# A decoder layer's token loop: another order of work, and the self-attention's value and output weights multiplied into one matrix on chip

## The diff under test

- The summed output weights are multiplied into the value weights once, ahead of the loop: `wu_s = Wv @ wosum` (256 x 256), by a transpose of `wv_s`, two matmuls and a copy; `bv @ wosum` goes into `bo_s`. In a pass, `u1 = xn1 @ wu_s` replaces v1, and `p1T * u1` replaces the two matmuls through oT1. p1 is transposed as it is; the division by its row sum moves into the residual add.
- Cross-attention values come from one matmul per tile with the tokens in order, instead of two with doubled columns; ctxV is loaded once instead of twice, and vblk is written by four copies instead of two.
- Order on VectorE: both halves of the maxima follow the first residual add; the statistics of the second and third norm, the residual add of the cross-attention, and the search for the best experts come behind them; xn2 is finished right after the keys' rotation, ahead of the copy of xn3T. Each norm has its own `st`.
- Order on TensorE: the first half of the cross-attention output comes ahead of the shared expert's first matmuls, which wait for one half of the probabilities instead of both; the slot counts go to B7 instead of B5.
- Order on ScalarE: the xn2T copy comes ahead of the exp of self-attention; the third norm's rsqrt ahead of the second's.
- Some extra waits (`past_wait`) are left out; sg and saT lie in `prob`.

```diff
 # TensorE
+            def next_u(t):
+                for h in range(C2):
+                    last = pe.matmul(B4[:, D:2 * D], xn1T[:, h * P:h * P + P], wu_s[:, h, :], start=h == 0, stop=h == 1)
+                last.then_inc(S["u_done"], 1)
+            def first_u():
+                pe.wait_ge(S["fold_step"], 2)
+                pe.wait_ge(S["wosum_done"], 1)
+                for h in range(C2):
+                    pe.matmul(SB[0][:, D * h:D * h + D], wvT[:, h * P:h * P + P], wosum[:], start=True, stop=True)
+                pe.matmul(SB[1][:, 0:D], bv_s[:].to_broadcast([P, P]), wosum[:], start=True, stop=True).then_inc(S["fold_step"], 1)
+                pe.wait_ge(S["fold_step"], 4)
+                next_u(0)
             def next_qkv(t):
...
-                for h in range(C2):
-                    last = pe.matmul(B4[:, 2 * P:3 * P], xn1T[:, h * P:h * P + P], wv_s[:, h, :], start=h == 0, stop=h == 1)
-                last.then_inc(S["qkv1_done"], 1)
+                if first(t):
+                    last.then_inc(S["qkv1_done"], 1)
+                    transpose2(SB[2], wv_s[:].rearrange("p c n -> p (c n)")).then_inc(S["fold_step"], 1)
+                else:
+                    next_u(t)
...
-                if early(n) is not None:
-                    pe.wait_ge(S["prob_done"], 2 * c + 2)
-                    shared_up(early(n))
...
                     av(0)
+                if early(n) is not None:
+                    pe.wait_ge(S["prob_done"], 2 * c + 1)
+                    shared_up(early(n))
...
-                    pe.transpose(B5[:, 0:P], p1n[:], ident[:]).then_inc(S["p1Tp_done"], 1)
+                    pe.transpose(B5[:, 0:P], p1[:], ident[:]).then_inc(S["p1Tp_done"], 1)
...
-                    pe.matmul(B5[:, 0:P], v1[:], p1T[:], start=True, stop=True).then_inc(S["oT1_done"], 1)
-                    pe.wait_ge(S["oT1_ev"], a + 1)
-                    pe.matmul(B7[:, 0:D], oT1[:], wosum[:], start=True, stop=True).then_inc(S["pr1_done"], 1)
+                    pe.matmul(B7[:, 0:D], p1T[:], u1[:], start=True, stop=True).then_inc(S["pr1_done"], 1)
...
-                    for s_ in range(2):
-                        last = pe.matmul(B5[:, D * s_:D * s_ + D], ctxV[:, s_, :, :].rearrange("c h k -> c (h k)"),
-                                         xwv_s[:], start=True, stop=True)
+                    pe.matmul(B5[:, 0:D], ctxV[:], xwv_s[:], start=True, stop=True).then_inc(S["v_done"], 1)
 # ScalarE
+            def next_u(t):
+                act.wait_ge(S["u_done"], t + 1)
+                act.activation(u1[:], B4[:, D:2 * D], ACT.Copy).then_inc(S["u_ev"], 1)
...
-                    act.wait_ge(S["oT1_done"], a + 1)
-                    act.activation(oT1[:], B5[:, 0:P], ACT.Identity, bias=bv_s[:]).then_inc(S["oT1_ev"], 1)
+                    if first(a):
+                        act.wait_ge(S["fold_step"], 3)
+                        act.activation(wu_s[:].rearrange("p c n -> p (c n)"), SB[0][:], ACT.Copy).then_inc(S["fold_step"], 1)
+                        next_u(0)
...
-                if live(0):
-                    rsqrt(1, a)
                 if live(2):
                     rsqrt(2, c)
+                if live(0):
+                    rsqrt(1, a)
                 if more(n):
                     next_xn1T(n + 1)
 # VectorE
-                    dve.tensor_scalar(p1n[:], p1[:], rsum1[:], None, ALU.mult).then_inc(S["p1n_done"], 1)
...
-                    dve.tensor_tensor(tile_of(xres, a), B7[:, 0:D], xbo[:], op=ALU.add).then_inc(S["x1_done"], 1)
-                    ln_stats(1, a)
+                    dve.scalar_tensor_tensor(tile_of(xres, a), B7[:, 0:D], rsum1[:], xbo[:], ALU.mult, ALU.add) \
+                        .then_inc(S["x1_done"], 1)
+                if live(1):
+                    maxima(b, 0)
                 if early(n) is not None:
                     shared_sum(early(n))
                 if live(1):
-                    maxima(b, 0)
+                    maxima(b, 1)
                 if live(2):
                     dve.tensor_tensor(tile_of(xres, c), B6[:, 0:D], xbout1[:], op=ALU.add).then_inc(S["x2_done"], 1)
-                (best experts, statistics of norm 3, maxima(b, 1) stood here)
+                (mstack, statistics of norms 3 and 2, best experts follow here)
...
                 if live(0):
+                    ln_step1(1, a)
                     dve.wait_ge(S["kp_done"], a + 1)
+                    ln_step2(1, a)
                     rope(B7, kr, ks, a, "ks_done")
                     ln_step3(1, a)
+                    ln_step4(1, a, xn2, "xn2_done")
                 if live(2):
                     dve.tensor_copy(xn3T[:], B6[:, 0:D]).then_inc(S["xn3T_ev"], 1)
...
-                if live(0):
-                    ln_step4(1, a, xn2, "xn2_done")
```

More of the change, by code:

```diff
@@ L116, in decoder_kernel @@
         ctxK = sb("ctxK", [P, P])
-        ctxV = sb("ctxV", [P, 2, 2, SEQ])
-        st = sb("st", [P, 6])
+        ctxV = sb("ctxV", [P, P])
+        st = [sb(f"st{k}", [P, 6]) for k in range(3)]
         ln = [(sb(f"mv{k}", [P, 2]), sb(f"lnv{k}", [P, 1]), sb(f"rs{k}", [P, 1]), sb(f"nt{k}", [P, 2]),
@@ L125, in decoder_kernel @@
         vT1 = sb("vT1", [P, P])
-        v1 = sb("v1", [P, P])
+        u1 = sb("u1", [P, D])
+        wvT = sb("wvT", [P, D])
+        wu_s = sb("wu_s", [P, C2, D])
         mx1 = sb("mx1", [P, 1])
@@ L340, in step @@
                         sp.wait_ge(S["v_done"], n - 1)
-                    for hp in range(2):
-                        sp.dma_start(ctxV[:, :, hp, :], ctxT[:, bass.ds((n - 1) * P, P)].rearrange("c (s k) -> c s k", s=2)) \
-                            .then_inc(S["ctxV_in"], 16)
+                    sp.dma_start(ctxV[:], ctxT[:, bass.ds((n - 1) * P, P)]).then_inc(S["ctxV_in"], 16)
                 if n == 1:
@@ L433, in next_xbo @@
                 pool.tensor_tensor(xbo[:], tile_of(xres, t), bo_s[:], op=ALU.add).then_inc(S["xbo_done"], 1)
+            pool.wait_ge(S["bo2_done"], 1)
             next_xbo(0)
@@ L441, in step @@
                     pool.tensor_copy(tile_of(xn3T_all, d), xn3T[:]).then_inc(S["xn3T_kept"], 1)
-                    held, away = hold(pool, d + 1), hold(pool, d * 16 * TOPK, 1)
-                    past_wait(pool)
-                    pool.wait_ge(S["xn3_done"], held)
+                    pool.wait_ge(S["xn3_done"], d + 1)
                     if not first(d):
-                        pool.wait_ge(S["scattered"], away)
+                        pool.wait_ge(S["scattered"], d * 16 * TOPK)
                     pool.tensor_copy(xrow[:, 0:D], xn3[:]).then_inc(S["row_done"], 1)
@@ L458, in step @@
                 if live(3):
[L460 to L465, removed]
+                    pool.wait_ge(S["row_done"], d + 1)
+                    pool.wait_ge(S["tok_done"], d + 1)
+                    pool.wait_ge(S["cw_done"], d + 1)
+                    pool.wait_ge(S["slots_done"], d + 1)
                     for k in range(TOPK):
@@ L521, in next_xn1T @@
                 act.activation(xn1T[:], B4[:, 0:D], ACT.Copy).then_inc(S["xn1T_ev"], 1)
+            def next_u(t):
+                act.wait_ge(S["u_done"], t + 1)
+                act.activation(u1[:], B4[:, D:2 * D], ACT.Copy).then_inc(S["u_ev"], 1)
             def next_qkv(t):
-                act.wait_ge(S["qkv1_done"], t + 1)
+                if first(t):
+                    act.wait_ge(S["qkv1_done"], 1)
+                else:
+                    act.wait_ge(S["u_done"], t + 1)
                 act.activation(kT1[:], B4[:, 0:P], ACT.Identity, bias=bk_s[:]).then_inc(S["kT1_ev"], 1)
                 act.activation(vT1[:], B4[:, P:2 * P], ACT.Identity, bias=bv_s[:]).then_inc(S["vT1_ev"], 1)
-                act.activation(v1[:], B4[:, 2 * P:3 * P], ACT.Copy).then_inc(S["v1_ev"], 1)
+                if first(t):
+                    act.wait_ge(S["fold_step"], 1)
+                    act.activation(wvT[:], SB[2][:, 0:D], ACT.Copy).then_inc(S["fold_step"], 1)
+                else:
+                    next_u(t)
             rsqrt(0, 0)
@@ L557, in step @@
                     probabilities(c, 1)
+                if live(1):
+                    act.wait_ge(S["xn2Tp_done"], b + 1)
+                    act.activation(xn2T[:], B6[:, 0:D], ACT.Copy).then_inc(S["xn2T_ev"], 1)
                 if live(0):
@@ L563, in step @@
                             if not first(a):
-                                act.wait_ge(S["p1n_done"], a)
+                                act.wait_ge(S["rsum1_done"], a)
+                                act.wait_ge(S["p1Tp_done"], a)
                         act.activation(p1[r, r], B5[r, r], ACT.Exp, bias=nmx1[r, :], scale=ASCALE,
@@ L611, in step @@
                     act.preload_act_table_set("natural_log_exp_and_others")
+                if live(2):
+                    rsqrt(2, c)
                 if live(0):
                     rsqrt(1, a)
-                if live(2):
-                    rsqrt(2, c)
                 if more(n):
@@ L621, in step @@
```

(123 more changed lines are left out.)

28 lines of the change are left out of this document (9 added, 19 removed).

## The program it belongs to

```python
# x: 32 sequences x 64 tokens x 256
x = x + self_attention(layernorm(x))     # values act as queries too; one key/value head, 16 equal outputs
x = x + cross_attention(layernorm(x), ctx, pos)   # 32 heads of 8, rotary positions
x = x + ffn(layernorm(x))                # 16 routed experts, 4 per token, and a shared expert

def self_attention(q):
    k = q @ Wk + bk;  v = q @ Wv + bv              # 128 wide
    attn = softmax(v @ k.T / 128)                  # in a sequence of 64
    out = attn @ v                                 # the same for 16 heads
    return concat(16 * [out]) @ Wo + bo            # = out @ (sum over heads of Wo) + bo
```

## Where the time went without the edit

| what | value |
|---|---|
| time, median of 3 | 686.13 us (682.53 to 687.56) |
| profiled execution, time / span | 679.99 us / 678.1 us |
| busy share of the span: TensorE, VectorE, ScalarE, GpSimd | 81%, 53%, 38%, 41% |
| chain that ended last: TensorE, VectorE, ScalarE, issue | 63%, 10%, 7%, 7% |
| maxima of the scores, L975 | 32 instructions, mean 1,200 ns |
| TensorE busy in 220 to 260 us (granted clock 1.00) | 34.67 of 40 us |
| VectorE, ScalarE busy in the same stretch | 31.52, 18.69 of 40 us |

### Profiler output for the unedited kernel

The page is one execution under the profiler, slowest core; times in us unless marked ns, Lnnn a source line. Parts: engine busy times, 40 slices in busy tenths (PEclk is TensorE's granted clock), DMA queues, the critical chain, the costliest instruction groups (busy, mean ns, idle before and its releaser), DMA issues.

```text
span 678.1 us, 18080 instructions
## 1 busy us (share of the span) xinstructions
PE 546.6 (81%) x6298; PEld 431.6 (64%) x6299; DVE 357.8 (53%) x1306; ACT 256.6 (38%) x707; POOL 275.9 (41%) x274
## 2 busy tenths in 40 slices
PE   2068889888898898887787878769999999999950
PEld 1056778777777777775666767546666666666730
DVE  4545756787767877687777354212233322333225
ACT  2354324644455445544324430223333333333310
POOL 1412213524354344534434322134555555555640
PEclk9569888999999999999989687989999999999975
DMA  8520220222123221222334001475656665656549
GB/s 263 181 82 15 61 60 35 95 70 87 47 83 93 62 84 45 94 78 78 94 96 148 35 26 49 130 133 91 104 96 97 101 102 100 96 96 104 96 81 337
DMA packets 63413, 64.86 MB, mean 96 GB/s; under 512 B 16240, under 2 KB 57456, under 8 KB 63216
## 3 DMA queue, kind: packets, MB, share of 16 engines
q1 hardware_dynamic: 48608, 43.55, 21.5%
q0 software_dynamic: 14448, 19.31, 17.6%
q10 hardware_dynamic: 288, 1.05, 0.5%
HBM read 35.66 MB, written 28.23 MB: 94 GB/s over the span
## 4 chain that ended last, share of the span: by engine, by line
PE 63%; DVE 10%; issue 7%; ACT 7%; SPq 6%; DMA 5%; POOL 1%; DVEq 0%; POOLq 0%; ACTq 0%
PE scores L1352 12%; PE scores L1361 12%; PE scores L1145 6%; PE bank L1209 5%; PE scores L1099 5%; PE bank L1085 5%; DVE mS L975 4%; PE bank L1073 3%; ACT probT L544 3%; PE bank L1133 2%; PE scores L1368 2%; PE bank L1155 2%; PE scores L1123 2%; DMA gate_s<-in_gate 1%; PE bank L1227 1%
## 5 line engine op out<-in xcount | busy, mean ns | idle before, releaser
L1352 PE MATMUL scores<-up_s,xn1T 128*128 x316 | 106.9, 461 | 0.7 <-ACT xn1T L647 0.7
L467 POOL DMA_INDIRECT routed<-xrow,sloti x64 | 63.5, 992 | 77.8 <-DVE sloti L814 63.2
L1361 PE MATMUL scores<-down_s,xn2T 88*128 x316 | 90.4, 409 | 2.6 <-DVE cosT L1041 1.8
L492 POOL DMA_INDIRECT acc<-cosT,sinT x40 | 62.4, 1560 | 73.0 <-DVE cosT L1041 60.7
L451 POOL TENSOR_TENSOR kT<-kr,ks 128x256 f32<-128x256 f32 x16 | 11.6, 726 | 166.9 <-DVE ks L982 166.9
L492 POOL DMA_INDIRECT acc<-cosT,probT x39 | 60.7, 1555 | 43.0 <-DVE cosT L1041 32.3
L1361 PEld LDWEIGHTS scores<-down_s,xn2T 88*128 88x128 f32 x316 | 54.3, 191 | 22.0 <-issue 16.1
L1352 PEld LDWEIGHTS scores<-up_s,xn1T 128*128 128x128 f32 x316 | 54.0, 191 | 17.8 <-issue 1.2
L1145 PE MATMUL scores<-xn3T_all,sup_s 128*128 128x128 f32 x384 | 53.8, 302 | 11.9 <-DVE saT L822 7.0
L1145 PEld LDWEIGHTS scores<-xn3T_all,sup_s 128*128 128x128 f32 x384 | 50.4, 214 | 13.8 <-DVE saT L822 7.4
L655 ACT ACTIVATE xn2T<-scores 88x256 f32<-88x256 f32 x79 | 30.0, 380 | 74.4 <-PE scores L1368 74.4
(11 more groups left out here) (208 smaller groups left out, 1126.6 us busy)
## 6 DMA issues: line engine op xcount, KB each, us to landing
up_s<-in_upw SPq DMA_DIRECT2D x16, 352.0 KB
sinT<-routed SPq DMA_DIRECT2D x40, 136.5 KB, 2.5
probT<-routed SPq DMA_DIRECT2D x39, 136.5 KB, 2.5
acc<-zeros SPq DMA_DIRECT2D x34, 128.0 KB
down_s<-in_downw SPq DMA_DIRECT2D x16, 176.0 KB
routed<-pad SPq DMA_DIRECT2D x17, 136.5 KB
ctxV<-in_ctxT SPq DMA_DIRECT2D x32, 64.0 KB, 2.2
xn3T_all<-acc SPq DMA_DIRECT2D x4, 512.0 KB, 6.3
```

Source lines behind the costliest of these rows:

```text
L467: pool.indirect_dma_start(routed, bass.IndirectOffsetOnAxis(ap=sloti[:, k:k + 1], axis=0), xrow[:], None).then_inc(S["scattered"], 16)
L492: pool.indirect_dma_start(acc[k % 2], bass.IndirectOffsetOnAxis(ap=xg[k][:, D:D + 1].bitcast(I32), axis=0), y[k], None, compute_op=ALU.add ...
L1352: last = pe.matmul(SB[0][:, 0:2 * INTER], xgT[:, h * P:h * P + P], up_s[:, bass.ds(e, 1), h, :].rearrange("p a n -> p (a n)"), start=h == ...
L1361: last = pe.matmul(SB[1][:, 0:D], aT[:, h, :], down_s[:, bass.ds(e, 1), h, :].rearrange("p a n -> p (a n)"), start=h == 0, stop=h == 1)
```

## Forecast, written ahead of the run

No engine was taken as full in the token loop: TensorE's fixed order halts where it crosses VectorE or ScalarE chains. 686 - 13 (shared-work passes) - 8 (passes without) - 2 (thin passes) + 4 (start) = 667 us, range 655 to 683.

## Measured

Change in run time: +1.5%.

The changed kernel took 688.47 us (median of 15 runs, 685.95 to 691.17), the kernel before 684.54 us in the same series; the ratio is 1.015, 95% interval 1.0119 to 1.0181. The profiled execution has a span of 686.4 us against 678.1 us. The ratio compares with the faster runs of the kernel before, near 678 us, since its 15 runs spread from 672.17 to 690.90 us; the two medians alone give 1.006. Either way the kernel did not become faster.

What follows compares the result with a forecast made beforehand.

Steps and rivals of the forecast that it cites:

- 13 us of gain in ten passes with the shared expert's work: Token-loop passes that include shared-expert work: net gain of about 1.3 us each, 13 us over ten passes.
- 8 us of gain in the passes without: Passes without shared work, 19.53 us each through VectorE: same moves and xn2 ahead of xn3T copy save about 2 us each.
- 2 us of loss in the start and the thin passes together: Start of the kernel charged 4 us; thin first and last passes expected to give back perhaps 2 us.
- about 1.3 us of gain per pass with shared work: Net of gains and costs in one shared-work pass, which took 21.62 us before the change.
- a product and an eviction off the path: Value product (0.43 us) and its eviction (about 0.45 with gaps) leave the path in each pass: 0.87 us gained.
- maxima moved together: Between first maximum and turned scores (3.53 us), statistics, residual add and index search move behind: 0.7 us gained.
- a wider u1: New product u1 on TensorE is twice as wide as v1: costs about 0.4 us per pass.
- later statistics: Second norm's statistics come so late that ScalarE's copy of the next xn1T waits: costs some 0.5 us per pass.
- the maxima and statistics: Before the turned scores: 0.7 us from work moved behind, plus about 0.5 for statistics no longer preceding the first maximum.
- a late copy of the next xn1T: ScalarE's copy in each shared-work pass waits some 0.5 us for the second norm's late statistics.
- charged 4 us for the fold: At the start, first residual add (37.07 us before) waits for the fold, a wide copy and first u1: 4 us lost.
- The way to the other side that was named: Late second-norm statistics hold ScalarE's queue; next tile's keys, values, u1 come 2 us later per pass: near 697 us; slower 0.09.

## Review

### Why the prediction was wrong

The prediction was 667 us (655 to 683) from 686; the change made the kernel slower, 688.47 us against 684.54 (ratio 1.015, 1.0119 to 1.0181; 1.006 by these medians). It had 13 us of gain in ten passes with the shared expert's work, and nine of them lost 15.0; 8 us of gain in the passes without, and three of them lost 2.0; and 2 us of loss in the start and the thin passes together, where the kernel had gained 10.7 us by the third set of turned scores (the second product of queries and keys, L1099, which cuts the trace into passes).

**The main cause, shown.** The change moves the shared expert's first 24 matmuls behind the transpose of xn2. That transpose overwrites the bank of the gate's logits and waits until VectorE has read them. Before, the 24 matmuls (2.94 us) ran during that wait; after, TensorE halts about 2.2 us in every pass of the full pipeline and then runs at the lower clock. With those matmuls alone put back where they were, the changed kernel took 658.64 us, ratio 0.9635 to the kernel before; with that one move made in the kernel before, it took 699.69 us, ratio 1.0223. This one piece of TensorE's order is the difference between 658.64 and 688.47 us.

**The missing step.** The sum had no term for this move. It went through the products, the maxima and the statistics, and never asked what stands beside the shared matmuls on the other engines. The trace of before held the answer: in the passes without shared work TensorE already waited for those logits, and the rows for it in the chain of waits, VectorE's reading of the logits (`lsh`) and then the transposes, were in the stretch that the prediction read:

```profile
319.61 0.15 DVE lsh L849
319.76 0.14 issue
319.90 0.41 PE bank L1073 x2
```

There TensorE had been idle for 1.37 us. A pass with shared work that no longer has it there becomes such a pass, and has to do the shared work besides.

**The clock, priced at nothing.** The sum counted every matmul at the duration of before and had no term for a lower clock. In the kernel before, the granted clock was 1.00 between 140 and 300 us, the upper level (2.4 GHz); in the kernel after, 0.85 and 0.87, a mix with the lower (1.2 GHz): in one pass it was 1.00 up to the halt, 0.50 for 4 us behind it, then 1.00 again. Behind such a halt the 24 shared matmuls took 4.53 us instead of 2.94, and the 64 of the cross-attention output 1.87 instead of 1.03. With the halt filled by matmuls that nobody reads, the clock stayed at 1.00 and the kernel took 659.67 us: three quarters of the damage per pass (2.72 of 3.62 us) came through the clock. The Trainium skill, page "TensorE: Matmul & The Clock Gate", section "HAM oscillation — how this bites in real kernels", tells of a loop in which a wait throttles the engine again in every iteration; this trace agrees on the loop, with about 4.5 us instead of 2.94 in pass after pass. The waits of that case in the Trainium skill are longer, about 3 to 5 us; here one of 2.17 us was enough.

**The rest of the sum: the size was right, most of its parts were not.** The prediction took about 1.3 us of gain per pass with shared work for the rest: a product and an eviction off the path, maxima moved together, a wider u1, later statistics. (The terms that it names come to 1.17.) With the shared matmuls put back where they were, a settled pass took 20.25 us instead of 21.62, a gain of 1.37 us. By stretches of one pass each (249.93 to 271.55 before, 186.35 to 206.60 with the matmuls put back):

| stretch of a pass (us) | before | shared matmuls put back |
|---|---|---|
| turned scores to transposes of xn2 | 9.06 | 8.68 |
| transposes to first residual add | 7.43 | 7.65 |
| first residual add to turned scores | 5.13 | 3.92 |

The last stretch, where the maxima and statistics were to give 1.2 us, is 1.21 shorter: right. The product and eviction, reckoned at 0.87, should have shortened the middle stretch, which became longer. In the traces ScalarE begins to write the transposed p1, which the new product needs, 5.28 us behind the transposes instead of 3.92, since the exp of self-attention now stands behind the copy of xn2T, and TensorE waits about 1 us for it; no run puts this order of ScalarE back. The wider u1 cost 0.42 us, as reckoned (1.03 against 0.61), but in the first stretch, which became shorter: the shared matmuls now wait for one half of the probabilities instead of both. TensorE's idle time of 0.49 us ahead of them is gone and they start 5.89 us behind the turned scores instead of 6.28, a gain that the sum did not have. The half microsecond charged to a late copy of the next xn1T did not occur in the changed kernel: the copy ended at 251.51, before TensorE came to it at 251.71. So that 1.37 lies near 1.3 is in part luck.

**Passes without shared work.** They were to gain 2 us each. Three of them took 61.76 us instead of 59.78: a loss of 0.66 each. They have the same wait before and after; it grew from 1.37 to 2.17 us, and the clock behind it fell: 0.83 or 0.84 over each of them, where before it was 1.00 in two and 0.92 in the third. With the halts filled by unread matmuls the clock was 1.00 and the three took 56.07 us, 1.24 less each than before. So the rest of the new order did gain there, about 1 us where the clock had been 1.00 before too, half of what was reckoned; the clock took more than that away. The wait grew since the add of the running count (128x16) is held while GpSimd computes a product (kblk), and since kblk now starts later relative to the add, the hold grew from 0.76 to 1.51 us: the add ends at 256.49, kblk at 256.46. With the add moved out of that time it took 0.16 us, the wait fell to 1.58 us, and the kernel took 666.23. The Trainium skill, page "SBUF — State Buffer", section "Who interferes with whom", states that a VectorE instruction with two SBUF inputs contends with a GpSimd instruction that reads SBUF; the trace agrees, and once the add was gone the next such instruction was held instead (1.07 us instead of 0.23, ending 0.08 us behind kblk).

**The start.** It was charged 4 us for the fold. The first residual add came 1.6 us later, yet the first set of turned scores 2.3 us and the third 10.7 us earlier (84.69 against 95.36). No run took this apart. From the first to the second set the granted clock was 1.00 in both traces, and that pass went from 18.59 to 15.32 us, so these 3.3 us are not the clock's; in the next one, 21.53 to 16.45 us, the clock was 0.84 before and 1.00 after, so part of that gain may be. The charge for the start was wrong, and the cause stays open.

**The way to the other side that was named** was a late copy of xn1T behind the second norm's statistics, ending near 697 us. The direction came true, the mechanism did not: no wait of TensorE's there shows among those between 60 and 345 us.

### What to carry to other kernels

Before a block of matmuls is moved, ask what wait it covers on its old place: list what the next instruction of the same engine needs, and when the other engines deliver it without the block. A short halt in a loop is to be priced twice, by its length and by the slower matmuls behind it; here a halt of 2.2 us cost 0.9 us by itself, against the pass without it, and another 2.7 by the clock. A total that agrees with a sum does not show that its terms are right: compare stretch by stretch. An instruction that two engines' memory use holds up is not cured by moving it alone: look at what takes its place.

### What the runs showed of the hardware

Added work made the kernel faster: eight matmul instructions per pass that nobody reads (1.97 us) raised the granted clock from about 0.86 to 1.00 and took 28.8 us off the time. A halt of 1.37 us per pass did not always lower the clock. In the kernel before, in the passes without shared work, it did not in the first two (the next transposes took 0.41 us at 319.90) and did in the third:

```profile
339.44 0.66 PE bank L1073 x2
340.10 1.86 PE bank L1085 x64
```

With the same halt in the passes with shared work (the move made alone in the kernel before), the matmuls behind it were slow in all nine of them (the 24 took 3.34 to 3.77 us instead of 2.94); with 1.58 us the clock fell in some passes and not in others. What decides between them is open. A VectorE add of 128x16 elements, 0.16 us by itself, took 1.51 us beside a GpSimd product, ending within 0.03 us of it.
